# Two 3x3 convolutions as F(2,3) minimal filtering along x, in a fused eight-core kernel

## The diff under test

For two neighbouring outputs of a row and three taps, four products (called frequencies here) take the place of six. The image plane is turned into four arrays of 32x16 tiles (two padded columns added or subtracted), and the weights of one row of taps into four: the first tap, the last, and (first + last + middle), (first + last - middle) with the factor 0.5 applied later. Three rows of taps by four frequencies by the three matmuls of a split product make 36 matmuls' worth of 512 columns for one convolution; frequency 0 is done in two halves of 256 columns in both convolutions, so that one convolution has 27 matmuls of 512 columns and 18 of 256. VectorE, ScalarE and GpSimd make the tiles, their high and low parts and the mixed weights, and put the four results together into even and odd columns. Between the columns of the denominators TensorE does one matmul and then two whose result nobody reads, and six more ahead of the first convolution. The taps of L1 do all high products of the first half before its low ones; the folded batch norms of L3 are computed later on VectorE, and their matmul and the filling of some buffers are moved too.

```diff
...
-        attn = sb("attn", [128, 2, H + 2, W + 2], F32R)
+        SLOT = 2 * (H + 2) * (W // 2)
+        tiles_low = sb("tiles_low", [128, 2 * SLOT], F32R)
...
+        plane = S4
...
+        def weights_of(cw, part, f):
+            return cw[:, part, 3 * C * f:3 * C * (f + 1)]
+        def column_of_taps(n, dx):
+            return cstage[n].rearrange("p (y x o) -> p y x o", y=3, x=3)[:, :, dx, :]
+        def raw_weights(n, f):
+            if f in (0, 3):
+                return column_of_taps(n, 0 if f == 0 else 2)
+            return wmix[n][f - 1].rearrange("p (y o) -> p y o", y=3)
...
+        def tile_columns(n, rows):
+            return plane[:, rows, n:n + W - 1:2]
+        def differences(f, rows):
+            a, b, op = ((0, 2, ALU.subtract), (1, 2, ALU.add), (2, 1, ALU.subtract), (1, 3, ALU.subtract))[f]
+            return tile_columns(a, rows), tile_columns(b, rows), op
...
+        INNER_ROWS = slice(1, H + 1)
+        FREQS = (0, 3, 1, 2)
+        SLOT2 = (3, 1, 2, 0)
...
+            def mixed_weights(n):
+                y = lambda ap: ap.rearrange("p (y o) -> p y o", y=3)
+                if n:
+                    pool.wait_ge(S["tp"], 3)
+                g.tensor_tensor(y(wsum), column_of_taps(n, 0), column_of_taps(n, 2), ALU.add).then_inc(S["tp"], 1)
+                pool.wait_ge(S["tp"], 3 * n + 1)
+                g.tensor_tensor(y(wmix[n][0]), y(wsum), column_of_taps(n, 1), ALU.add).then_inc(S["tp"], 1)
+                g.tensor_tensor(y(wmix[n][1]), y(wsum), column_of_taps(n, 1), ALU.subtract).then_inc(S["tp"], 1)
+            def pool_low(slot, f, rows):
+                g.tensor_tensor(tiles_of(slot, 1, rows), sums_of(f, rows), tiles_of(slot, 0, rows).bitcast(F32), ALU.subtract)\
+                    .then_inc(S["tp"], 1)
+            def pool_sums(f, rows):
+                a, b, op = differences(f, rows)
+                g.tensor_tensor(sums_of(f, rows), a, b, op).then_inc(S["tp"], 1)
+            pool.wait_ge(S["c_in"], 32)
+            mixed_weights(0)
+            mixed_weights(1)
+            for n, f in enumerate(FREQS):
+                pool.wait_ge(S["wh"], 6 + n)
+                g.tensor_tensor(split_weights(c2, 1, f), raw_weights(1, f), split_weights(c2, 0, f).bitcast(F32), ALU.subtract)\
+                    .then_inc(S["tp"], 1)
+            pool.wait_ge(S["img"], 1)
+            pool_sums(0, inner_rows(0))
+            pool.wait_ge(S["tp"], 11)
+            pool.wait_ge(S["th"], 1)
+            pool_low(0, 0, inner_rows(0))
+            pool.wait_ge(S["img"], 2)
+            pool_sums(1, INNER_ROWS)
+            pool.wait_ge(S["tm"], 6)
+            pool_sums(3, INNER_ROWS)
+            pool.wait_ge(S["tp"], 14)
+            pool.wait_ge(S["th"], 4)
+            pool_low(SLOT2[3], 3, INNER_ROWS)
+            pool.wait_ge(S["tm"], 8)
+            pool_sums(1, INNER_ROWS)
...
+            def warm(b, n):
+                for _ in range(n):
+                    mm(bank(b), wkvq[:, 0, 0:128], half_of(xs[:, 0, :], 0), start=True, stop=True)
...
+                warm(0, h + 1)
...
-            def conv(cw, banks, high, low, done, before=None):
...
+            def products(out, cw, f, slot, part, wparts, first, rows, start=False, stop=False):
+                n, last = 0, len(rows) * len(wparts) - 1
+                for dy in rows:
+                    for i in wparts:
+                        m = mm(out, weights_of(cw, i, f)[:, dy * C:(dy + 1) * C], tiles_of(slot, part, slice(dy + first[0], dy + first[1])),
+                               start=start and n == 0, stop=stop and n == last)
+                        n += 1
+                return m
+            def whole(b, cw, f, slot, high, n_high, low, n_low, done):
+                pe.wait_ge(S[high], n_high)
+                products(bank(b), cw, f, slot, 0, (0, 1), (0, H), (0, 1, 2), start=True)
+                pe.wait_ge(S[low], n_low)
+                products(bank(b), cw, f, slot, 1, (0,), (0, H), (0, 1, 2), stop=True).then_inc(S[done], 1)
...
+            warm(1, 6)
             pe.wait_ge(S["zeroed"], 4)
...
-            conv(c1, (4, 5), "ah", "al", "c1_ps")
...
-            conv(c2, (6, 7), "hh", "hl", "c2_ps")
...
+            pe.wait_ge(S["wh"], 5)
+            pe.wait_ge(S["wl"], 5)
+            upper, lower = (0, HR), (HR, H)
+            out0, out1 = bank(0)[:, 0:256], bank(5)[:, 256:512]
+            pe.wait_ge(S["th"], 1)
+            products(out0, c1, 0, 0, 0, (0, 1), upper, (0, 1), start=True)
+            pe.wait_ge(S["th"], 2)
+            products(out0, c1, 0, 0, 0, (0, 1), upper, (2,))
+            products(out1, c1, 0, 0, 0, (0, 1), lower, (0, 1, 2), start=True)
+            pe.wait_ge(S["tp"], 12)
+            pe.wait_ge(S["tl"], 1)
+            products(out0, c1, 0, 0, 1, (0,), upper, (0, 1, 2), stop=True)
+            products(out1, c1, 0, 0, 1, (0,), lower, (0, 1, 2), stop=True).then_inc(S["c1_ps"], 1)
+            whole(1, c1, 1, 1, "th", 3, "tl", 2, "c1_ps")
+            whole(2, c1, 2, 2, "ta", 1, "tl", 3, "c1_ps")
+            whole(3, c1, 3, 3, "ta", 2, "tl", 4, "c1_ps")
+            pe.wait_ge(S["wh"], 9)
+            pe.wait_ge(S["tp"], 10)
+            whole(7, c2, 3, SLOT2[3], "th", 4, "tp", 15, "c2_ps")
+            whole(5, c2, 1, SLOT2[1], "th", 5, "tl", 5, "c2_ps")
+            whole(6, c2, 2, SLOT2[2], "ta", 3, "tl", 6, "c2_ps")
+            pe.wait_ge(S["ta"], 4)
+            pe.wait_ge(S["tl"], 7)
+            for last, part in ((bank(4)[:, 0:256], upper), (bank(3)[:, 256:512], lower)):
+                products(last, c2, 0, SLOT2[0], 0, (0, 1), part, (0, 1, 2), start=True)
+                products(last, c2, 0, SLOT2[0], 1, (0,), part, (0, 1, 2), stop=True).then_inc(S["c2_ps"], 1)
...
+            pe.wait_ge(S["x1h"], 2)
+            for n in range(3):
+                spatial(0, n, 0)
+            pe.wait_ge(S["x1l"], 1)
+            for n in range(3):
+                spatial(0, n, 1).then_inc(S["tap_ps"], 1)
+            pe.wait_ge(S["x1h"], 4)
+            pe.wait_ge(S["x1l"], 2)
...
+            for n, cw in enumerate((c1, c2)):
+                for f in FREQS:
+                    if f in (1, 2):
+                        act.wait_ge(S["tp"], 3 * n + f + 1)
+                    a_(split_weights(cw, 0, f), raw_weights(n, f), ACT.Copy).then_inc(S["wh"], 1)
...
+                a_(plane[:, inner_rows(h), 1:W + 1], image(half_of(raw, h), W), ACT.Identity, bias=vec("rb")).then_inc(S["img"], 1)
...
+            act.wait_ge(S["tm"], 2)
+            act_high(2, 2)
+            act.wait_ge(S["tm"], 3)
+            act_high(3, 3)
+            act.wait_ge(S["c1_ps"], 2)
+            a_(mixes[0], bank(1), ACT.Identity, scale=0.5, bias=vec("c1b")).then_inc(S["img"], 1)
...
+                for k in range(2):
+                    act.wait_ge(S["x1"], 2 * h + k + 1)
+                    a_(x1p[:, 0, image_rows(h), PADD + 1 - k:PADD + W:2], x1[:, image_rows(h), 1 - k:W:2], ACT.Copy).then_inc(S["x1h"], 1)
...
+            def low_weights(f):
+                dve.wait_ge(S["wh"], 2 + FREQS.index(f))
+                low(split_weights(c1, 1, f), raw_weights(0, f), split_weights(c1, 0, f)).then_inc(S["wl"], 1)
...
+            low_weights(0)
+            low_weights(3)
...
+                if h == 0:
+                    low_weights(1)
+                    low_weights(2)
...
+            def high_tiles(slot, f, rows):
+                a, b, op = differences(f, rows)
+                v.tensor_tensor(tiles_of(slot, 0, rows), a, b, op).then_inc(S["th"], 1)
+            def plain_sums(f, rows):
+                a, b, op = differences(f, rows)
+                v.tensor_tensor(sums_of(f, rows), a, b, op).then_inc(S["tm"], 1)
+            def low_tiles(slot, f, rows):
+                low(tiles_of(slot, 1, rows), sums_of(f, rows), tiles_of(slot, 0, rows)).then_inc(S["tl"], 1)
+            dve.wait_ge(S["zeroed"], 4)
+            dve.wait_ge(S["img"], 1)
+            high_tiles(0, 0, inner_rows(0))
+            dve.wait_ge(S["img"], 2)
+            high_tiles(0, 0, inner_rows(1))
+            plain_sums(0, inner_rows(1))
+            dve.wait_ge(S["tm"], 1)
+            dve.wait_ge(S["th"], 2)
+            low_tiles(0, 0, inner_rows(1))
+            high_tiles(1, 1, INNER_ROWS)
+            dve.wait_ge(S["tp"], 13)
+            dve.wait_ge(S["th"], 3)
+            low_tiles(1, 1, INNER_ROWS)
+            plain_sums(2, INNER_ROWS)
+            plain_sums(3, INNER_ROWS)
+            dve.wait_ge(S["ta"], 1)
+            low_tiles(2, 2, INNER_ROWS)
+            dve.wait_ge(S["ta"], 2)
+            low_tiles(3, 3, INNER_ROWS)
+            dve.wait_ge(S["bias_ps"], 1)
+            v.tensor_tensor(fbias[:], bank(4)[0:96, 0:3], w("pwb")[0:96, :], ALU.add).then_inc(S["w1"], 1)
+            tiled = lambda ap: image(ap, W // 2)
+            base0, low0 = mixes[0], mixes[2]
+            dve.wait_ge(S["img"], 3)
+            dve.wait_ge(S["c1_ps"], 2)
```

(138 more changed lines are left out.)

144 lines of the change are left out of this document (45 added, 99 removed).

## What the kernel has to compute

```python
# L0, the stage of the change; the stages L1 (dilated separable convolutions with attention),
# L2 (state-space scan) and L3 (deformable convolution) follow on its output
Qn, Kn = Q / norm(Q, axis=1), K / norm(K, axis=1)
denom = 1.0 / (n + einsum('bnk,bk->bn', Qt, Kn.sum(-1)) + EPS)
wv = (vsum[:, :, None] + qkv) * denom[:, None, :]
attn = einsum('oc,bchw->bohw', rw, wv) + rb
h = conv_general_dilated(attn, c1w, (1, 1), 'SAME') + c1b    # 3x3, 128 -> 128 channels
h = conv_general_dilated(h, c2w, (1, 1), 'SAME') + c2b       # 3x3, 128 -> 128 channels
return h * x + x
```

## Baseline

| | |
|---|---|
| time, median of 3 runs | 213.02 us (212.78 to 222.6) |
| the profiled execution's own time | 212.23 us |
| its span, slowest core; all cores | 210.4 us; 208.1 to 210.4 us |
| TensorE busy (matmuls) | 182.3 us, 87% of the span, 770 instructions |
| VectorE, ScalarE, GpSimd busy | 116.8, 91.1 and 56.2 us |
| convolution matmuls (L473) | 108, first at 33.19 us, the last ends at 62.39 us |
| taps of the next stage (L502) | start at 62.23 us, 36 matmuls |

### Its profile

How to read it: one execution, slowest core, us unless ns; L and a number is a source line. 1 busy time by engine, 2 the same in 40 slices (tenths; PEclk the granted TensorE clock), 3 DMA queues, 4 the chain that set the end, 5 groups by cost and what they waited for, 6 DMA issues and landing times. The chain is left out here.

```text
span 210.4 us, 2275 instructions; the slowest of 8 cores (208.1 to 210.4 us)
## 1 busy us (share of the span) xinstructions
PE 182.3 (87%) x770; PEld 116.0 (55%) x770; DVE 116.8 (56%) x258; ACT 91.1 (43%) x181; POOL 56.2 (27%) x69
## 2 busy tenths in 40 slices
PE   0199968999999998899969958989799899998992
PEld 0199656777776435335746734578445454444541
DVE  0366479203216979610475678267397987479431
ACT  2256432002117562874332115358865566355503
POOL 8600030004000000000260007003467888733220
PEclk9999996999999999999996999999999999999999
DMA  5867000000000000000000000030011011100101
GB/s 143 271 204 224 3 0 2 0 0 3 2 0 0 0 0 0 0 3 0 0 0 0 3 0 0 0 112 26 25 42 37 25 48 39 48 19 0 50 0 51
DMA packets 3388, 7.27 MB, mean 35 GB/s; under 512 B 560, under 2 KB 2224, under 8 KB 3120
## 3 DMA queue, kind: packets, MB, share of 16 engines
q1 hardware_dynamic: 2176, 3.41, 5.4%
q10 hardware_dynamic: 432, 2.14, 3.2%
q0 software_dynamic: 768, 1.57, 2.3%
HBM read 6.00 MB, written 1.11 MB: 34 GB/s over the span
## 5 line engine op out<-in xcount | busy, mean ns | idle before, releaser
L473 PE MATMUL psum<-attn,c 128*128 128x512 f32 x108 | 28.3, 425 | 2.8 <-ACT c L891 2.7
L368 POOL DMA_INDIRECT G<-quad_table,ix x24 | 24.0, 998 | 23.9 <-PE psum L721 15.1
L520 PE MATMUL psum<-xs,identr 128*128 128x512 f32 x89 | 27.6, 423 | 0.0
L473 PEld LDWEIGHTS psum<-attn,c 128*128 128x128 f32 x108 | 21.5, 201 | 9.1 <-issue 3.1
L1439 DVE TENSOR_TENSOR G<-psum,G 128x1024 f32<-128x1024 f32 x12 | 14.6, 1216 | 9.3 <-ACT G L1027 7.2
L520 PEld LDWEIGHTS psum<-xs,identr 128*128 128x128 f32 x89 | 16.3, 189 | 5.8 <-issue 3.2
L334 POOL TENSOR_TENSOR work<-x 128x256 f32<-128x256 f32 x2 | 1.5, 726 | 55.7 <-DVE x L1253 55.7
L1023 ACT ACTIVATE G<-psum,wt 128x512 f32<-128x512 f32 x16 | 10.9, 684 | 9.4 <-PE psum L705 6.4
L401 PE MATMUL psum<-wkvq,xs 128*128 128x256 f32 x24 | 5.5, 421 | 9.9 <-DVE xs L1096 9.9
L727 PE MATMUL psum<-G,E 128*128 128x512 f32 x24 | 12.7, 612 | 0.0
L748 PE MATMUL psum<-G,work 128*128 128x512 f32 x24 | 12.2, 592 | 0.0
(11 more groups left out here) (276 smaller groups left out, 339.1 us busy)
## 6 DMA issues: line engine op xcount, KB each, us to landing
G<-in_spread SPq DMA_DIRECT2D x1, 1152.0 KB, 6.0
wt<-in_rest ACTq DMA_DIRECT2D x1, 1127.0 KB, 12.5
G<-in_convs SPq DMA_DIRECT2D x1, 576.0 KB, 12.1
G<-in_convs ACTq DMA_DIRECT2D x1, 576.0 KB, 13.4
quad_table<-work SPq DMA_DIRECT2D x1, 576.0 KB, 3.4
xin<-in_x SPq DMA_DIRECT2D x1, 512.0 KB, 7.1
out_x<-res SPq DMA_DIRECT2D x4, 128.0 KB, 1.9
wa<-in_first ACTq DMA_DIRECT2D x1, 385.0 KB, 7.3
```

Source lines behind the costliest of these rows:

```text
L368: pool.indirect_dma_start(gathers[:, h, k, t, :], None, table, bass.IndirectOffsetOnAxis(ap=ix[:, at:at + 1], axis=0)).then_inc(gathered[K ...
L473: m = mm(bank(banks[h]), cw[:, i, tap * C:(tap + 1) * C], attn[:, j, dy + HR * h:dy + HR * h + HR, dx:dx + W], start=n == 0, stop=n == 26)
L520: mm(bank(b), identr[:], half_of(xs[:, 0, :], 0), start=True, stop=True)
```

## Timing with the edit

New time over old: 0.9726, so faster.

The changed kernel took 206.91 us (median of 4 runs, 205.79 to 207.12). Against the kernel before the ratio is 0.9726, 95% interval 0.9691 to 0.9762, which on 213.02 us is 5.8 us faster. (Disturbed executions of the kernel before, above 220 us, are left out of every ratio.) The profiled execution took 206.88 us.

What follows compares the result with a forecast made beforehand. TensorE was taken to bound the convolutions: 3.0 and 4.5 us from fewer matmuls, 1.5 from an earlier start and about 1 between them made 10 us, less 1.5 for waits; 204.5 us expected, range 200.5 to 208.5.

Steps and rivals of the forecast that it cites:

- fewer matmul columns on TensorE: In the convolutions: 10.4 us each in place of 14.93 and 13.40, removing 4.5 and 3.0 us.
- Price of a matmul: In the convolutions: 0.248 us for 512 columns, 0.204 us for 256, so 10.4 us per convolution.
- new tiles would keep up: In the convolutions, per frequency: three VectorE passes, 2.1 us, against nine matmuls, 2.2 us, nearly balanced.
- the handover between them: Between the convolutions: matmuls there go and the second's first tiles come from an earlier complete result, about 1 us.
- the first can also start some 1.5 us earlier: Ahead of the first convolution: ScalarE's rounding of the second's weights, which it waited for, is done earlier; 1.5 us gained.
- the spread itself would run faster: Reciprocals' spread ahead of the first convolution: TensorE stays busier before it, so it may run faster; no separate size.
- 1.5 us for new waits: In the convolutions' new feeds and before the next stage's taps: an allowance of 1.5 us lost to waits.
- the later stages moving as a block: After the convolutions and the waits before the taps: what follows shifts unchanged, nothing allowed.
- The strongest way to a slower kernel: Convolutions and taps: VectorE passes doubled, TensorE starved at clock 0.57, taps 4 us later; slower by over 2%: chance 0.04.

Runs made afterwards that it cites:

- another lost 1.5 to 1.8: Changed kernel with GpSimd's additions that mix the taps' weights begun only after VectorE's normalisation of the keys: 208.38 us, ratio 0.9813 to the kernel before.

## Afterwards

### Why the prediction was right in direction and too large

The forecast was 204.5 us from 213.02, 8.5 us less; measured were 206.91 us and, from the ratio 0.9726, 5.8 us less. It is faster, and inside the range, but with two thirds of the forecast gain.

**The main cause of the measured gain was the forecast's: fewer matmul columns on TensorE.** With only the middle column of taps left out of the kernel before (36 matmuls a convolution in place of 54, nothing added) the stretch of both convolutions fell from 29.16 to 20.25 us and the kernel from 212.31 to 203.32 us. The changed kernel's stretch is 19.45 us.

**Price of a matmul.** The forecast took 0.248 us for 512 columns, and the second convolution of the changed kernel shows 0.247. For 256 columns it took 0.204 us, the mean of the kernel's opening product; in the convolutions they cost 0.12 us, so a convolution's matmuls are 27 x 0.247 + 18 x 0.12 = 8.8 us of work and not 10.4. The reading was wrong and not only the size: that product begins at the pace of the low clock, 0.213 us from start to start as in a stretch at granted clock 0.50, and ends at 0.118 us. This error of 1.6 us a convolution made the forecast too careful, and by luck it covered a second one, that new tiles would keep up: each convolution lasts 9.8 us, 1.0 us more than its matmuls. Beside GpSimd's work on the tiles VectorE's passes of 512 columns took 1.45 and 1.56 us in place of 0.69, which the forecast's near balance of 2.1 us of passes against 2.2 us of matmuls had left out, and TensorE waited 0.39 us there for a low part from GpSimd. The forecast had both convolutions 8.5 us shorter with the handover between them; they were 9.7 us shorter.

**The step that failed: "the first can also start some 1.5 us earlier".** From the first matmul of the kernel to the first of the convolutions it took 23.05 us before and 23.31 after (means of the cores). The wait ahead of the first convolution, once for its rounded weights, did shrink (2.70 to 1.84 us), but this was paid for ahead of it. GpSimd's additions for the mixed weights ran beside VectorE's normalisation of the keys and stretched its two instructions, 0.69 us each before, to 1.18 and 1.28 us on the slowest core. From the first matmul to the denominators' product it took 11.91 us before and 12.54 after (means): 12.2 to 13.3 us on the six cores where one or both were stretched, 11.9 and 11.6 on the two where neither was. And the way from the denominators' product to the spread of the reciprocals grew by 1.0 us, with the three unread matmuls in it. With these three taken out it was 0.6 us shorter, but the spread and the wait behind it were 1.6 to 1.7 us longer: they seem to give back 0.8 to 1.1 us more than they cost, which the times of the whole kernels (207.34 against 206.54 us) are too coarse to settle. That the spread itself would run faster is not shown: it took 2.99 us before and 2.46 after, but 2.50 in the kernel before with nothing changed ahead of it and only the convolutions' middle column of taps left out.

**The term that was too small: 1.5 us for new waits, with the later stages moving as a block.** Ahead of the taps of the next stage TensorE waits 1.94 us where it had waited for nothing, and on up to four cores the clock then falls to 0.50 and the taps take 10.54 us in place of 9.1. In the mean that is 2.10 + 0.74 = 2.8 us. Most of it isn't the arithmetic of the join: GpSimd's copy of the selection matrices, free of charge in the kernel before, where VectorE had little to do then, now stretches one VectorE product of 256 columns from 0.43 to 1.81 us. With the copy alone moved behind the taps' operands the wait was 0.56 us, the taps 9.11 us on every core and the kernel 204.50 us, against 206.54 of the changed one beside it. With the 1.0 us of waits inside each convolution the new waits come to some 4.8 us. Behind the taps the stages did move as a block (139.1 us before and after).

The sum by stretches, in means of the cores: -9.71 for the convolutions, +0.26 ahead of them, +2.10 and +0.74 at the taps, is -6.6 us. In the first profile of the changed kernel its first matmul also began 0.44 us later than before (9.73 us against 9.29), which a second profile didn't show (9.31 us). The kernel's time is that of its slowest core, and the cores lie further apart than before (201.3 to 205.1 us against 208.1 to 210.4), in which the clock, low on some cores and not on others, has at least a part (201.3 us at a mean granted clock of 0.994, 205.1 at 0.979): so a mean gain of over 6 us is 5.8 us of time.

The strongest way to a slower kernel had VectorE's passes at twice their time throughout and the clock low in the convolutions. The passes over every second column took their ordinary 0.69 us except beside GpSimd, and the convolutions ran at 1.00 on all cores. Six unread matmuls ahead of them have a share in that: without them the stretch of both convolutions was 20.22 us in place of 19.43, and on five cores the clock was at 0.50 for part of the first one.

The Trainium skill, "SBUF — State Buffer", section "Who interferes with whom", says that a VectorE instruction with two SBUF inputs contends with a GpSimd instruction that reads SBUF and not with one that only writes it. The trace agrees: the product with both inputs in SBUF that began beside GpSimd's copy took 1.81 us and ended 0.28 us behind it, subtractions of 512 columns with both inputs in SBUF took their ordinary 0.7 us beside GpSimd's memset, and an addition with one input in PSUM took 0.42 us beside the copy.

### What to carry to other kernels

When a change gives an engine more to do, look at what its neighbours do in the same stretch: work that was free beside an idle VectorE has a price once VectorE is on the path, and it is found by comparing the duration of one instruction at two places of the same trace. Moving such work is not enough, it has to land where nothing waits; here one move won 2.0 us and another lost 1.5 to 1.8. A short new idle time of TensorE is to be costed with the clock of the stretch behind it and on all cores, as a program is as slow as its slowest one. And a cost taken from the first products of a kernel is to be checked for the clock they ran at, by the durations of single matmuls, before it is used elsewhere.

### What the runs showed of the hardware that was not expected

A matmul of 256 columns behind its own weight load cost 0.12 us in the convolutions at granted clock 1.00. Of the 24 that open the kernel (0.204 us in the mean on core 7 of the kernel before) the earlier ones start 0.213 us apart, as at granted clock 0.50, and the later ones 0.12 us. On 39 of 64 cores (eight in each of eight profiles) the pace changes within these 24, each time within 0.2 us of the profile's first record of the clock (13.93 us on that core); on the others all 24 come at 0.213 us. Ahead of that record the table prints 1.00. An idle time of 1.94 us ahead of the taps let the clock fall on four cores of eight in one execution of the changed kernel and on three in another, and one of 0.56 us on none. Unread matmuls are no free insurance: when the clock is already at 0.50 the six ahead of the convolution take 2.91 us in place of 1.65 and delay it.
